# Sparse attention on one core: weighings in two parts of 256 queries, head sums by narrow matmuls and one transposition, late lists in the ring of score banks

**Profiler page.** One profiled execution on the slowest core, in us unless ns is written; L12 is line 12 of the kernel. 1 busy time (PEld: TensorE's weight loads), 2 busy tenths in 40 slices (PEclk: granted clock), 3 DMA queues, 4 the chain that ended last, 5 costly groups with the idle time before them and its releaser, 6 DMA issues.

```text
span 517.6 us, 9413 instructions
## 1 busy us (share of the span) xinstructions
PE 440.4 (85%) x3253; PEld 213.0 (41%) x3253; DVE 395.7 (76%) x1063; ACT 311.1 (60%) x457; POOL 216.9 (42%) x301
## 2 busy tenths in 40 slices
PE   3677667799999999999999999999999967089873
PEld 3342542233433433434433343333334327079773
DVE  8788958788888888678778867888889944836542
ACT  2425200377777777577667757778777863058652
POOL 3200277643415375267338524534000400077775
PEclk9888555599999999789888988999999995579997
DMA  8033500011210202110110010010000004022210
GB/s 248 1 122 91 136 8 6 18 33 25 54 43 26 57 23 47 40 37 26 25 55 2 5 35 4 6 30 7 3 2 2 22 1 143 0 72 60 66 30 22
DMA packets 20431, 21.11 MB, mean 41 GB/s; under 512 B 5964, under 2 KB 16016, under 8 KB 20384
## 3 DMA queue, kind: packets, MB, share of 16 engines
q1 hardware_dynamic: 14928, 16.12, 10.8%
q0 software_dynamic: 5168, 4.00, 3.9%
q10 hardware_dynamic: 288, 0.39, 0.2%
HBM read 14.41 MB, written 7.27 MB: 42 GB/s over the span
## 4 chain that ended last, share of the span: by engine, by line
PE 66%; DVE 16%; issue 7%; POOL 6%; DMA 3%; ACT 1%; POOLq 0%; DVEq 0%; ACTq 0%
PE OP L1504 19%; PE ST L1488 12%; PE ST L1464 7%; PE SC L1442 6%; DVE tile_max L1070 5%; PE SC L1440 4%; POOL G L565 4%; PE ST L1634 3%; PE SC L1623 3%; PE OP L1512 2%; DMA KV<-rows_dram,owner 2%; DVE PR L940 2%; PE OP L1589 1%; PE ST L1394 1%; PE ST L1459 1%
## 5 line engine op out<-in xcount | busy, mean ns | idle before, releaser
L1070 DVE TENSOR_REDUCE tile_max<-SC 128x1 f32<-128x410 f32 (+1 forms) x512 | 271.1, 576 | 54.9 <-PE SC L1440 51.6
L794 ACT ACTIVATE PR<-ST 128x1024 f32<-128x1024 f32 (+1 forms) x224 | 208.4, 962 | 55.0 <-PE ST L1488 54.3
L565 POOL DMA_INDIRECT G<-kv_dram,idx x104 | 105.5, 1015 | 148.5 <-ACT PR L794 88.7
L1488 PE MATMUL ST<-QS,KT 51*128 51x512 bf16 (+1 forms) x416 | 109.3, 401 | 1.8 <-DMA QS<-MT 1.5
L1504 PE MATMUL OP<-PR,VS 128*32 128x512 f32 x768 | 108.8, 640 | 0.7 <-ACT PR L794 0.4
L1440 PE MATMUL SC<-KT,QS 48*128 48x410 bf16 x256 | 80.2, 368 | 1.9 <-ACT KT L760 1.0
L1442 PE MATMUL SC<-KT,QS 48*128 48x409 bf16 x128 | 47.1, 368 | 3.7 <-DVE tile_max L1070 0.3
L1488 PEld LDWEIGHTS ST<-QS,KT 51*128 51x128 bf16 (+1 forms) x416 | 29.2, 96 | 50.0 <-issue 37.1
L689 POOL DMA_INDIRECT KV<-rows_dram,owner x23 | 24.7, 1072 | 50.5 <-DVE owner L1276 43.8
L1444 PE MATMUL SC<-KT,QS 48*128 48x358 bf16 x128 | 43.4, 339 | 0.7 <-DVE tile_max L1070 0.7
L1464 PE MATMUL ST<-C,OS 128*128 128x32 f32 x248 | 38.8, 281 | 0.2
(11 more groups left out here) (257 smaller groups left out, 553.4 us busy)
## 6 DMA issues: line engine op xcount, KB each, us to landing
kv_dram<-KV SPq DMA_DIRECT2D x4, 512.0 KB, 2.9
WE<-in_w_fc SPq DMA_DIRECT2D x8, 256.0 KB
WE<-in_w_proj SPq DMA_DIRECT2D x8, 256.0 KB
G<-kv_dram,idx POOLq DMA_INDIRECT x104, 2.5
q_parts_dram<-QP SPq DMA_DIRECT2D x3, 512.0 KB, 3.7
QS<-q_parts_dram SPq DMA_DIRECT2D x16, 96.0 KB
X<-in_x SPq DMA_DIRECT2D x4, 256.0 KB, 6.0
QS<-q_parts_dram SPq DMA_DIRECT2D x16, 64.0 KB
```

The source lines that it names most:

```text
L565: pool.indirect_dma_start(G[:, i % 2, slot_of(s), :], None, kv_dram, bass.IndirectOffsetOnAxis(ap=idx[:, i, s:s + 1].bitcast(U32), axis=0) ...
L794: nc.scalar.activation(PR[:, k, 0:cols], ST[:, (KSTEPS * n + k) % 2, 0:cols], ACT.Exp, scale=float(D) ** -0.5).then_inc(exp_done, 1)
L1070: v.tensor_reduce(tile_max[:, n % 2, at_col:at_col + 1], bank(RING_AT["unit", u])[:, 0:410 - f], AX.X, ALU.max).then_inc(s_reduced, 1)
L1488: last = mm(ST[:, at_step % 2, 512 * e:512 * e + 512], KT[rows, i % 2, P * tile:P * tile + P], QS[rows, i % 2, CHUNK * c:CHUNK * (c + 1)], ...
```

**Old kernel.**

| | before |
|---|---|
| median of 3 runs | 516.41 us (515.47 to 518.68) |
| profiled execution, span | 517.6 us |
| TensorE busy, matmuls | 440.4 us (85%) |
| VectorE busy | 395.7 us (76%) |
| ScalarE busy | 311.1 us (60%) |
| GpSimd busy | 216.9 us (42%) |
| chain that ended last, TensorE | 66% |
| chain that ended last, VectorE | 16% |
| attention chunks | about 92 to 420 us of the span |

**Reference program.**

```python
def reference(x, ...):
    h = layernorm(x) * (1 + ca) + sa
    q, k, v = split_heads(h @ qkv_w.T + qkv_b)            # 16 heads of 8
    rs = sigmoid(sigmoid(relu(h @ r_w1.T + r_b1) @ r_w2.T + r_b2))
    keep = top_k(rs of each head, int(0.4 * L))           # 819 keys
    w = softmax(where(keep, q @ k.T / sqrt(8), -1e30))
    x = x + ga * (w @ v)
    h = layernorm(x) * (1 + cb) + sb
    e = argmax(h @ router_w.T)                            # one of 8 experts a token
    return x + gb * (square(relu(h @ fc[e])) @ proj[e].T)
```

**Patch.** Each weighing of two steps is made in two parts of 256 queries, with its own semaphore count; a chunk has seven pieces where it had four, and they stand at other places between the steps. The sums over the four groups are made with the table `sum_groups` as the stationary operand (four matmuls of 32 output rows over 128 columns); ScalarE copies the result to `OSUM`, and one transposition turns it. The order on ScalarE follows: it copies the sums before the fourth exponential, and the fifth exponential stands ahead of the copies of the lists. The late lists get a bank of the ring of score units, twice per list, where they had columns of the step buffers.

```diff
+PIECES = 7
+LIST_AFTER = 12
...
+            if j == LIST_AFTER and n in LIST_BESIDE:
+                ring.append(("codes", LIST_BESIDE[n]))
+            if j == LIST_AFTER and n - 1 in LIST_BESIDE:
+                ring.append(("rows", LIST_BESIDE[n - 1]))
...
+            def copy_sums(n):
+                act.wait_ge(sums_done, n + 1)
                 if n >= 1:
                     act.wait_ge(otr_done, n)
-                nc.scalar.activation(OS[:, :], OP[:, :], ACT.Copy).then_inc(o_copied, 1)
+                nc.scalar.activation(OSUM[:, :], summed_o(n), ACT.Copy).then_inc(sums_copied, 1)
...
             for n in range(NCH):
-                weights(n, 0, 1)
-                weights(n, 1, 1)
+                weights(n, 0, 2)
+                weights(n, 1, 2)
                 if n >= 1:
                     copy_o(n - 1)
-                weights(n, 2, 3)
+                weights(n, 2, 5)
                 if n % NQ == 1 and n // NQ + 1 < NP:
                     copy_kt(n // NQ + 1)
-                weights(n, 3, 2)
                 if n >= 1:
-                    act.wait_ge(otr_done, n)
+                    copy_sums(n - 1)
+                weights(n, 3, 4)
                 if n + 1 < NCH:
                     copy_mt(n + 1)
                 if n >= 1:
                     copy_ot(n - 1)
+                weights(n, 4, 5)
                 if n in LIST_BESIDE:
                     copy_codes(LIST_BESIDE[n])
                 if n - 1 in LIST_BESIDE:
                     copy_rows(LIST_BESIDE[n - 1])
-                weights(n, 4, 3)
-                weights(n, 5, 4)
-                weights(n, 6, 4)
+                weights(n, 5, 7)
+                weights(n, 6, 7)
...
-            def turn_o(n, tiles):
+            def sum_o(n):
                 pe.wait_ge(o_copied, n + 1)
-                for t in tiles:
-                    last = mm(turned_o(n)[:, 32 * t:32 * t + 32], OS[:, P * t:P * t + P], cc("sum_groups"),
-                              start=True, stop=True)
-                if tiles[-1] == 3:
-                    last.then_inc(otr_done, 1)
+                for t in range(4):
+                    last = mm(summed_o(n)[32 * t:32 * t + 32, :], cc("sum_groups"), OS[:, P * t:P * t + P],
+                              start=True, stop=True, skip_group_check=True)
+                last.then_inc(sums_done, 1)
+
+            def turn_o(n):
+                pe.wait_ge(sums_copied, n + 1)
+                nc.tensor.transpose(turned_o(n), OSUM[:, :], ident).then_inc(otr_done, 1)
...
-            def weigh(n, steps_, first=False):
+            def weigh(n, steps_, half):
...
-                    last = mm(OP[32 * g:32 * g + 32, :], VS[:, i % 2, tile, :], PR[:, k, 512 * e:512 * e + 512],
-                              start=first, stop=False, skip_group_check=True)
+                    at_q = 256 * half
+                    last = mm(OP[32 * g:32 * g + 32, at_q:at_q + 256], VS[:, i % 2, tile, :],
+                              PR[:, k, 512 * e + at_q:512 * e + at_q + 256],
+                              start=first and half == 0, stop=False, skip_group_check=True)
...
                 for k in range(KSTEPS):
 
                     e = 1 - ORDER[units[0]][3] if units else 0
+                    scores(n, k, 0 if k == 3 else e, True)
+                    unit()
                     if k == 3:
-                        scores(n, k, 0, True)
+                        if n >= 1:
+                            sum_o(n - 1)
+                        weigh(n, (0, 1), 0)
+                        continue
+                    scores(n, k, 1 - e, False)
+                    unit()
+                    if k == 1:
                         unit()
+                    if k < 2 and n >= 1:
+                        weigh(n - 1, (5, 6), k)
+                    if k == 2 and n % NQ == 1 and n // NQ + 1 < NP:
+                        turn_k(n // NQ + 1)
+                    if k == 4:
                         if n >= 1:
-                            turn_o(n - 1, (0, 1))
+                            turn_o(n - 1)
+                        if n + 1 < NCH:
+                            turn_m(n + 1)
                         unit()
-                        if n >= 1:
-                            turn_o(n - 1, (2, 3))
+                        unit()
                         if n in LIST_BESIDE:
                             index_mm(LIST_BESIDE[n])
                         if n - 1 in LIST_BESIDE:
                             row_to_partition(LIST_BESIDE[n - 1])
-                        if n + 1 < NCH:
-                            turn_m(n + 1)
-                        continue
-                    scores(n, k, e, True)
-                    unit()
-                    scores(n, k, 1 - e, False)
-                    unit()
-                    if k == 1:
-                        if n >= 1:
-                            weigh(n - 1, (5, 6))
-                        unit()
-                    if k == 2 and n % NQ == 1 and n // NQ + 1 < NP:
-                        turn_k(n // NQ + 1)
-                    if k == 4:
-                        weigh(n, (0, 1), first=True)
-                        unit()
+                        weigh(n, (0, 1), 1)
                     if k == 5:
-                        weigh_shared(n)
-                weigh(n, (2, 4))
-                unit()
+                        weigh(n, (2, 4), 0)
+                weigh_shared(n)
+                weigh(n, (2, 4), 1)
```

More of the change, by code:

```diff
@@ L251, in build @@
         OS = sb("OS", [P, 512])
+        OSUM = sb("OSUM", [P, P])
         OTS = sb("OTS", [P, 2, NT, 32])
@@ L311, in tokens_of @@
             if i >= AHEAD:
-                n = NQ * (i - 3) + 3
-                return (ST[0:2 * CODES, (KSTEPS * n + 3) % 2, 768:768 + 2 * ROWS],
-                        ST[:, (KSTEPS * (n + 1) + 3) % 2, 896:896 + STEPS])
+                return (bank(RING_AT["codes", i])[0:2 * CODES, 0:2 * ROWS],
+                        bank(RING_AT["rows", i])[:, 0:STEPS])
             return SC[0:2 * CODES, [0, 2][i % 2], 0:2 * ROWS], [OP[:, 0:STEPS], ST[:, 0, 0:STEPS]][i % 2]
@@ L325, in turned_o, with summed_o @@
             return ST[:, (KSTEPS * (n + 1) + 3) % 2, 640:640 + P]
+        def summed_o(n):
+            if n == NCH - 1:
+                return SC[:, 1, 0:P]
+            return ST[:, (KSTEPS * (n + 1) + 3) % 2, 832:832 + P]
         def cc(name):
@@ L364, in build @@
         rec_ready = sem("rec_ready")
+        sums_done = sem("sums_done")
+        sums_copied = sem("sums_copied")
         prepared0 = sem("prepared0")
@@ L606, in prep_v @@
                 if i >= 2:
-                    pool.wait_ge(pv_done, 4 * NQ * (i - 1))
+                    pool.wait_ge(pv_done, PIECES * NQ * (i - 1))
                 nc.gpsimd.tensor_copy(VS[:, b, 0:12:2, 0:D], G[:, b, 0:12:2, D:2 * D]).then_inc(v_step, 1)
@@ L774, in copy_o @@
             def copy_o(n):
-                act.wait_ge(pv_done, 4 * (n + 1))
+                act.wait_ge(pv_done, PIECES * (n + 1))
+                if n >= 1:
+                    act.wait_ge(sums_done, n)
+                nc.scalar.activation(OS[:, :], OP[:, :], ACT.Copy).then_inc(o_copied, 1)
+            def copy_sums(n):
+                act.wait_ge(sums_done, n + 1)
                 if n >= 1:
                     act.wait_ge(otr_done, n)
-                nc.scalar.activation(OS[:, :], OP[:, :], ACT.Copy).then_inc(o_copied, 1)
+                nc.scalar.activation(OSUM[:, :], summed_o(n), ACT.Copy).then_inc(sums_copied, 1)
             def copy_ot(n):
@@ L791, in weights @@
                 if n >= 1:
-                    act.wait_ge(pv_done, 4 * (n - 1) + weighed)
+                    act.wait_ge(pv_done, PIECES * (n - 1) + weighed)
                 cols = 512 if k == 3 else 1024
@@ L816, in _ @@
                     copy_rows(LIST_BESIDE[n - 1])
-                weights(n, 4, 3)
-                weights(n, 5, 4)
-                weights(n, 6, 4)
+                weights(n, 5, 7)
+                weights(n, 6, 7)
             copy_o(NCH - 1)
+            copy_sums(NCH - 1)
             copy_ot(NCH - 1)
@@ L1392, in index_mm @@
                     pe.wait_ge(code_copied, i - 1)
+                if i >= AHEAD:
+                    ring(("codes", i))
                 for t in range(NT):
@@ L1402, in row_to_partition @@
                     pe.wait_ge(idx_ready, i - 1)
+                if i >= AHEAD:
+                    ring(("rows", i))
                 to_row = cc("to_row").rearrange("p (e w s) -> p e w s", e=2, w=GROUPS)
@@ L1425, in ring @@
                     pe.wait_ge(kt_ready, number)
+                elif kind == "codes":
+                    pe.wait_ge(code_copied, number + 1)
+                elif kind == "rows":
+                    pe.wait_ge(rows_copied, number - AHEAD + 1)
                 else:
@@ L1477, in scores @@
                         pe.wait_ge(ot_ready, n)
[L1478 to L1481, removed]
                     if k == 5 and n + 1 < NCH:
@@ L1491, in scores @@
```

(32 more changed lines are left out.)

**Estimate beforehand.** It took VectorE and TensorE to hold each other through three banks, VectorE's 51.6 us of waiting being the ceiling; 516.4 - 9 (chunks) - 3 (late lists) + 1 (end) = 505.4 us, predicted as 505 us, between 495 and 514 us.

**Outcome.** Run time went down by 4.7%.

| | before | after |
|---|---|---|
| median | 517.54 us (4 runs, 515.47 to 519.98) | 494.92 us (4 runs, 493.08 to 496.46) |
| ratio, 95% interval | 1 | 0.9532 (0.9491 to 0.9573) |
| span of the profiled execution | 517.6 us | 494.7 us |
| mean granted TensorE clock | 0.868 | 0.881 |
| undisturbed chunk, from one copy of the weighed sums to the next | 9.48 us | 8.58 us |

The kernel became 4.7% faster, 22.6 us. First the page's groups after; the first line answers to the earlier trace rows.

A forecast was written before the change was run, and what follows sets the result against it.

The forecast's parts named there:

- The chunks: Attention stage: 31 undisturbed chunks each lose about 0.3 us of waiting, some 9 us in all.
- The late lists: Chunks with a late list: spreading that work over two places gives back some 3 us in all.
- The end: End of the attention stage: ScalarE's added copy of the sums comes onto the path, adding under 1 us.
- An undisturbed chunk loses about 0.3 us of waiting: Attention stage: shorter weighing bursts let VectorE wait less, about 0.3 us off a chunk of 9.49 us.
- The reason given for the waits: VectorE at the ring: a 1.07 us burst outlasts two filled banks, about 1.1 us of maxima; 0.64 us doesn't.
- TensorE's own work hardly changes: TensorE in a chunk: split weighings cost +0.6 us, the new sums with their transposition give -0.5 us.
- The other side: ScalarE's longer waits hold back steps TensorE needs, 0.5 us a chunk beyond savings: 522 us; slower by over 1%: 0.10.

**Why the prediction had the right sign and half the size.**

The forecast was 505 us, in a range of 495 to 514 us; measured were 494.92 us, just below that range. The direction was right, and so was the thought that VectorE, which takes the maxima of TensorE's score units from a ring of three banks, runs dry behind a weighing. The gain was twice what the sum said: 22.6 us, not 11 us. An undisturbed chunk below is one of the 32 chunks of 512 queries without a list of kept tokens (a late list) or other added work beside it.

**The main cause.** Putting score units and steps between two halves of each weighing takes most of VectorE's waits away (0.90 to 0.20 us in a chunk), and only with that does TensorE's saved time in the sums count in full. Undisturbed chunks fell from 9.48 to 8.58 us, and the 23 chunks that neither make nor follow a late list gave 20.3 of the 22.9 us between the two profiled spans. With whole weighings put back alone, the chunk took 9.44 us and the kernel 513.58 us (0.984 of the kernel before on that chip, against 0.953 for the change). With the two halves directly behind one another it took 9.46 us and 516.15 us (0.992). With the old sums put back alone it took 9.21 us and 510.77 us (0.980); with both put back 9.59 us and 518.84 us (0.996), so that the new places of the pieces alone give nothing in such a chunk.

**The sum, term by term.** The chunks were put at -9 us; at the measured 0.88 us, the 29 chunks ahead of the last two gave 25.6 us. The late lists were put at -3 us beyond that and gave 2.8 us. The end was put at +1 us; the last two chunks and what follows them cost 1.4 us. The first chunk was not in the sum and cost 4.1 us.

**"An undisturbed chunk loses about 0.3 us of waiting": this step failed.** The chunk lost 0.90 us, and of that only a part is waiting. Score units and steps, with the waits ahead of them, held TensorE 4.85 us before and 4.29 us after: 0.56 us, about twice the term. The other 0.35 us are work of TensorE's own, which the forecast held to hardly change (next step). VectorE's waits fell by 0.70 us, from 0.90 us in the chunk (0.24 + 0.37 + 0.29) to 0.20 us; the forecast took a third of the 0.90 us. Nor do the 0.56 us have to be waiting alone: before, some units stood alone between other pieces and held TensorE 0.27 us each (starts at 390.53 and 390.81), while after, a unit and a step's matmul that start together hold it 0.19 us for both (starts at 366.04 and 366.23). How much of the 0.56 us is either was not tried apart.

The reason given for the waits was not right in its numbers either: a weighing of 1.07 us does not outlast two maxima of about 1.1 us. VectorE ran dry because the stretch is longer than the weighing: from the last unit ahead of one to the next unit it was 1.28 us (385.05 to 386.33), and that unit's maximum started 0.42 us later (386.75).

The forecast also added work and waiting as if they were separate. They are not: the new sums are worth 0.15 us a chunk beside whole weighings and 0.63 us beside halves, about the 0.62 us of TensorE's time that they save. The Trainium skill, "Perfetto Trace Analysis", section "Optimizing Scalar/DVE Operations", says of ScalarE and VectorE that, where they aren't saturated and yet cause bubbles on other engines, breaking up instructions may let work finish sooner. Here it was TensorE's weighings that were broken up, and the trace agrees with the same thought: the broken pieces are dearer (0.57 us for half of 1.00 us) and the chunk is shorter.

**"TensorE's own work hardly changes": mis-sized.** The forecast was +0.6 us a chunk for the splitting and -0.5 us for the sums, and the +0.1 us that this makes did not enter its sum. It read durations, which overlap (1.07 and 0.43 us); from start to start a whole weighing holds TensorE 1.00 us and the shared one 0.36 us. By starts, three pairs of halves cost 0.39 us more than three whole weighings (3.38 against 3.00 us). The sums fell from 1.12 to 0.50 us, -0.62 us: 0.24 us for the four narrow matmuls, and 0.26 us for the transposition, which had been put at 0.3 us without a row. The shared weighing fell from 0.36 to 0.24 us, which the forecast did not have. Together that is -0.35 us a chunk instead of +0.1 us. For the sums the Trainium skill, "TensorEngine Tiling (Array Packing)", section "When to Use Tiling", advises this exchange: where the moving side has 32 columns, swap stationary and moving operand and use four column tiles. The trace agrees: 1.12 us became 0.24 us plus the transposition that the swap asks for.

**The late lists: the right number by luck.** The forecast was 3 us back by spreading their work over two places. Their six chunks gave 8.1 us, of which 5.3 us is six times the 0.88 us of any chunk; 2.8 us are left. The two places in the ring show no share in them: with the lists back in the step buffers these chunks took 61.7 us, less than the 64.5 us of the change. The granted clock in the lowest 10 us window at each of the three lists was 1.00, 0.85 and 0.90 after, and 0.66, 0.75 and 0.83 before. That shorter stalls keep the clock up is argued from these rows only; no run isolates it.

**What the forecast left out.** The first half weighing stands a step earlier than the whole one did. In the first chunk it waits 1.72 us for GpSimd's copy of the values, VectorE then waits 2.72 us for units, and the first copy of the weighed sums comes 4.1 us later (1.0 us of it from before the chunk). After:

```profile
101.85 1.08 PE L1534 MATMUL OP<-PR,VS 128*32 128x256 f32 x8 [1.72 <-POOL VS L628]
...
103.52 2.08 DVE L1091 TENSOR_REDUCE tile_max<-SC 128x1 f32<-128x410 f32 x4 [2.72 <-PE SC L1469]
```

TensorE's clock has a part in this. The windows from 100 to 110 us, before and then after (the granted clock is the third number from the end):

```profile
100.00:110.00 10.00, 9.18 (x69) 2.65 (x66) 7.15 (x16) 6.31 (x7) 6.00 (x12) 0.76 0.10 31
...
100.00:110.00 10.00, 8.28 (x60) 2.22 (x61) 5.02 (x11) 3.84 (x6) 5.16 (x13) 0.50 0.12 32
```

After, the clock was at its lower level, 1.2 GHz, through the whole window, and a half weighing took 1.08 us where it takes 0.64 us at the upper one; by windows of 2 us the clock rose between 104 and 106 us before and between 110 and 112 us after. With whole weighings at the later step the copy came at 109.99 us of the span, against 112.74 us. That the wait of 1.72 us is what held the clock down was not tried by itself.

**The other side.** The feared case, ScalarE holding back the steps through its longer chain, does not show: the trace puts 19.6 and 12.3 us between 110 and 380 us down to exponentials, in pieces of 0.4 us at most, and in an undisturbed chunk such a piece is no longer than one that nothing ended (0.41 us both).

**What to carry to other kernels.**

Where two engines share a short ring of buffers, look for the longest stretch between two fills of the ring before you look at the sum of the producer's work, and count it from fill to fill, not by the one piece of work that stands in it. Here putting the ring's work between two halves of that piece paid, though the halves cost more. Price work saved on the producer only after that. While waits absorb it, it is worth a fraction (0.15 of 0.62 us here), and afterwards all of it. A row that puts idle time of weight loads down to another engine can hold the producer's own work: compare it with a like place where nothing was waited for. Before pieces move to an earlier place, look at the first pass, where their inputs may not be there yet.

**What the runs showed of the hardware that was not expected.**

In these runs the price of splitting lies at the change of neighbours, not in the smaller size. Two halves of 256 columns directly behind one another held TensorE 0.98 to 1.00 us, as long as one weighing of 512 (0.98 to 1.00 us); with other matmuls between them they took 0.57 us each, 0.14 us more for the pair. In the same way the shared weighing takes 0.36 us ahead of a step's matmul and 0.24 us ahead of another weighing. The Trainium skill, "TensorEngine Tiling (Array Packing)", section "Key Properties", says that changing the tiling mode drains TensorE while changing only the tile does not. The weighings use column groups of 32 and the steps do not, so the 0.12 to 0.14 us agree with that; that it is the drain was not tried by itself.
